# Attention scores in fp32 on groups of 32 rows instead of bf16 pieces on 75 rows, with the rope products moved to GpSimd

### What is the reference?

```python
def _L0_attn_b_ref(x, qkv_w, qkv_b, proj_w, proj_b):        # rope attention, B, N, C = 32, 256, 128
    q, k, v = split(x @ qkv_w.T + qkv_b)                     # (B, 16, 256, 8)
    q, k = _apply_rope(q), _apply_rope(k)
    attn = jax.nn.softmax(jnp.einsum('bhnd,bhmd->bhnm', q, k) * 8 ** -0.5, axis=-1)
    out = jnp.einsum('bhnm,bhmd->bhnd', attn, v)
    return out.transpose(0, 2, 1, 3).reshape(B, N, C) @ proj_w.T + proj_b
# _L1_attn_a_ref: the same without rope.

def _L1_attn_b_ref(queries, keys, values, Wq_w, Wq_b, Wk_w, Wk_b, Wv_w, Wv_b):   # 512 keys, shared by all
    q, k, v = relu(queries @ Wq_w.T + Wq_b), relu(keys @ Wk_w.T + Wk_b), relu(values @ Wv_w.T + Wv_b)
    attn = jax.nn.softmax(jnp.einsum('bhsd,bhtd->bhst', qh, kh) / sqrt(8), axis=-1)
    return transposed(jnp.einsum('bhst,bhtd->bhsd', attn, vh)) + queries
```

### What does the change do?

Heads are laid out so that head h has its 8 depth rows at the start of row group h % 4, and column block h // 4. The operands are fp32, 32 rows per group: rows 0 to 7 data, rows 8 to 30 zero (cleared once, in the first experts layer), row 31 the maximum (q side) times -1 (k side). The scores for the maxima are taken for head h ^ 2 beside the transposed scores of head h, and the two kinds alternate matmul by matmul. The split into pieces and the trips over DRAM are gone: DMAs go from SBUF to SBUF, the maxima as one fp32 transpose. ScalarE copies q and k out of PSUM in all three layers (in rope also their rotated partners), and GpSimd makes the two rope products and the sum. The prologue is one step shorter.

```diff
-PIECES = 3
-STACK = PIECES * PIECES * AD
-M_ROWS = PIECES
+ROWS = 32
+SLOTS = P // ROWS
+M_ROW = ROWS - 1
...
-            o = d * AH + h
+            o = (h % SLOTS) * ROWS + d * (AH // SLOTS) + h // SLOTS
...
+    place = lambda h: (slice((h % SLOTS) * ROWS, (h % SLOTS) * ROWS + M_ROW), h // SLOTS)
+    place_m = lambda h: (slice((h % SLOTS) * ROWS, (h % SLOTS + 1) * ROWS), h // SLOTS)
+    max_col = lambda h: ((h % SLOTS) * (AH // SLOTS) + h // SLOTS) * J
...
-    PIPE = (base - 5, base + NB + 1, *LOOPED, 4)
+    PIPE = (base - 4, base + NB + 1, *LOOPED, 4)
...
-        def scores_max(b, u4, h, m):
+        def scores_max(b, u4, h, m, t):
             k = b * NUN + h * UH + m
-            after(eng, max_done, k + 1 - BACK[h * UH + m])
...
+            rows, g = place(h ^ 2)
+            if t == 0:
+                after(eng, max_done, k + 1 - BACK[h * UH + m])
...
             if cross:
-                x = nc.tensor.matmul(dst[:, :], qs[0:STACK, u4, h, m * P:(m + 1) * P], ks[0:STACK, h, :], start=True, stop=True)
+                nc.tensor.matmul(dst[:, :], qs[rows, u4, g, m * P:(m + 1) * P], ks[rows, g, :], start=True, stop=True).then_inc(sq_ps, 1)
             else:
-                for t in range(J):
-                    x = nc.tensor.matmul(dst[:, t * T:(t + 1) * T], qs[0:STACK, u4, h, t * P:(t + 1) * P], ks[0:STACK, u4, h, :], start=True, stop=True)
-            x.then_inc(sq_ps, 1)
+                x = nc.tensor.matmul(dst[:, t * T:(t + 1) * T], qs[rows, u4, g, t * P:(t + 1) * P], ks[rows, u4, g, :], start=True, stop=True)
+                if t == J - 1:
+                    x.then_inc(sq_ps, 1)
...
-            for t in range(2):
-                c = (2 * m + t) * P
-                kk = ks[0:STACK + M_ROWS, h, c:c + P] if cross else ks[0:STACK + M_ROWS, u4, h, c:c + P]
-                x = nc.tensor.matmul(bank[ST + (h * UH + m) % 2][:, t * T:(t + 1) * T], kk, qs[0:STACK + M_ROWS, u4, h, :], start=True, stop=True)
-            x.then_inc(st_ps, 1)
+            c = (2 * m + t) * P
+            kk = ks[rows, g, c:c + P] if cross else ks[rows, u4, g, c:c + P]
+            x = nc.tensor.matmul(bank[ST + (h * UH + m) % 2][:, t * T:(t + 1) * T], kk, qs[rows, u4, g, :], start=True, stop=True)
+            if t == 1:
+                x.then_inc(st_ps, 1)
...
-                    if live(s + 2):
-                        scores_max(s + 2, (par + 2) % 4, h, m)
-                    if live(s):
-                        scores(s, par, h, m)
+                    for t in range(2):
+                        if live(s + 2) and (t == 0 or not cross):
+                            scores_max(s + 2, (par + 2) % 4, h, m, t)
+                        if live(s):
+                            scores(s, par, h, m, t)
...
-                    nc.tensor.transpose(e.bank_b16[T_BANK][0:MR, 0:P], e.a_mpart[:, v1, :, :].rearrange("p c g -> p (c g)"), e.identb).then_inc(mrow_ps, 1)
+                    nc.tensor.transpose(bank[T_BANK][0:MR, 0:P], e.a_max[:, v1, :], e.ident).then_inc(mrow_ps, 1)
...
+                    nc.scalar.activation(e.a_pre[:, 0, :], bank[Q_BANK][:, 0:T], ACT.Identity, bias=e.bias_col[:, cq + i:cq + i + 1])
+                    nc.scalar.activation(e.a_pre[:, 1, :], bank[Q_BANK][:, T:2 * T], ACT.Identity, bias=e.bias_col[:, C_BQR + i:C_BQR + i + 1]).then_inc(qk_read, 1)
...
-                nc.vector.scalar_tensor_tensor(out=e.a_rot[:, 0, :], in0=src[:, 0:T], scalar=e.bias_col[:, cq + i:cq + i + 1],
-                                               in1=e.konst[:, (K_COSQ, K_COSK)[i]:(K_COSQ, K_COSK)[i] + T], op0=ALU.add, op1=ALU.mult)
...
-                    split(eng, e.a_qk[:, u, i, :], lambda c: e.a_part[:, u, i, c, :], lambda c: e.a_left[:, c, :], part, k * N_STEP, split_done)
...
+                    nc.gpsimd.tensor_tensor(e.a_rot[:, 0, :], e.a_pre[:, 0, :], e.konst[:, cos:cos + T], ALU.mult)
+                    nc.gpsimd.tensor_tensor(e.a_rot[:, 1, :], e.a_pre[:, 1, :], e.konst[:, sin:sin + T], ALU.mult).then_inc(turned, 1)
+                    eng.wait_ge(turned, k + 1)
+                    after(eng, stacked, (b - 1) * (16 * N_READ))
+                    nc.gpsimd.tensor_tensor(e.a_qk[:, v1, i, :], e.a_rot[:, 0, :], e.a_rot[:, 1, :], ALU.add).then_inc(qk_done, 1)
...
-                eng.dma_start(e.bounce_m, e.a_mrow[0:MR, :]).then_inc(mwrote, 16)
-                eng.wait_ge(mwrote, (b + 1) * 16)
-                eng.dma_start(qs[STACK:STACK + M_ROWS, (par + 1) % 4, :, :].rearrange("c h t -> c (h t)"),
-                              e.bounce_m.rearrange("(c g) q -> c (g q)", c=PIECES)).then_inc(mstack, 16)
...
+                for i in range(SLOTS):
+                    eng.dma_start(qs[i * ROWS + M_ROW:i * ROWS + M_ROW + 1, (par + 1) % 4, :, :].rearrange("c g t -> c (g t)"),
+                                  e.a_mrow[i * per:(i + 1) * per, :]).then_inc(mstack, 16)
...
+                    for i in range(SLOTS):
+                        eng.dma_start(to[i * ROWS:i * ROWS + AD, q4, :, :].rearrange("d g t -> d (g t)"),
+                                      e.a_qk[i * ROWS:(i + 1) * ROWS, v1, x, :]).then_inc(stacked, 16)
```

More of the change, by code:

```diff
@@ L89, in shape_constants @@
     sin = np.repeat(np.sin(freqs).T, 2, axis=0)
-    cos, sin = (np.repeat(a, AH, axis=0).astype(np.float32) for a in (cos, sin))
+    cos, sin = (a[depth].astype(np.float32) for a in (cos, sin))
     k[:, K_COSQ:K_COSQ + T] = cos * np.float32(A_SCALE)
@@ L953 @@
 BESIDE = {
-    "rope": dict(values=((1, 0), (3, 0)), group=3, operand=(3, 9), v=6, mrow=4, turn=(6, 10), oT=13, out=2, xT=14, xn=12, stats=(0, 2, 3)),
-    "plain": dict(values=((1, 0), (3, 0)), group=3, operand=(3, 9), v=6, mrow=4, turn=(6, 10), oT=13, out=2, xT=14, xn=5, stats=(0, 2, 3)),
-    "cross": dict(values=((1, 1), (2, 0), (2, 1), (3, 1)), group=3, operand=(4,), v=NONE, mrow=5, turn=(8, 12), oT=14, out=NONE, xT=12, xn=10, stats=(3, 5, 6)),
+    "rope": dict(values=((1, 0), (3, 0)), group=3, operand=(3, 9), v=6, mrow=3, turn=(6, 10), oT=13, out=1, xT=14, xn=12, stats=(0, 2, 3)),
+    "plain": dict(values=((1, 0), (3, 0)), group=3, operand=(3, 9), v=6, mrow=3, turn=(6, 10), oT=13, out=1, xT=14, xn=5, stats=(0, 2, 3)),
+    "cross": dict(values=((1, 1), (2, 0), (2, 1), (3, 1)), group=3, operand=(4,), v=NONE, mrow=3, turn=(8, 12), oT=14, out=NONE, xT=12, xn=10, stats=(3, 5, 6)),
 }
@@ L1065, in pe @@
     def pe(eng):
         before(eng)
-        def scores_max(b, u4, h, m):
+        def scores_max(b, u4, h, m, t):
             k = b * NUN + h * UH + m
-            after(eng, max_done, k + 1 - BACK[h * UH + m])
-            if h == 0 and m == 0:
+            rows, g = place(h ^ 2)
+            if t == 0:
+                after(eng, max_done, k + 1 - BACK[h * UH + m])
+            if t == 0 and h == 0 and m == 0:
                 eng.wait_ge(stacked, (b + 1) * (16 * N_READ))
                 if cross:
-                    eng.wait_ge(kv_stacked, 16 * PIECES * PIECES)
+                    eng.wait_ge(kv_stacked, 16 * SLOTS)
@@ L1081, in scores_max, with scores @@
-            x.then_inc(sq_ps, 1)
-        def scores(b, u4, h, m):
+                x = nc.tensor.matmul(dst[:, t * T:(t + 1) * T], qs[rows, u4, g, t * P:(t + 1) * P], ks[rows, u4, g, :], start=True, stop=True)
+                if t == J - 1:
+                    x.then_inc(sq_ps, 1)
+        def scores(b, u4, h, m, t):
             k = b * NUN + h * UH + m
-            after(eng, exp_done, k - 1)
-            if h == 0 and m == 0:
-                eng.wait_ge(mstack, (b + 1) * 16)
+            rows, g = place_m(h)
+            if t == 0:
+                after(eng, exp_done, k - 1)
+            if t == 0 and h == 0 and m == 0:
+                eng.wait_ge(mstack, (b + 1) * (16 * SLOTS))
@@ L1144, in body @@
                 if h == at["mrow"] and live(s + 1):
-                    eng.wait_ge(msplit, s + 2)
+                    eng.wait_ge(max_done, (s + 2) * NUN)
                     after(eng, out_done, s - 1)
-                    nc.tensor.transpose(e.bank_b16[T_BANK][0:MR, 0:P], e.a_mpart[:, v1, :, :].rearrange("p c g -> p (c g)"), e.identb).then_inc(mrow_ps, 1)
+                    nc.tensor.transpose(bank[T_BANK][0:MR, 0:P], e.a_max[:, v1, :], e.ident).then_inc(mrow_ps, 1)
                 for i in range(NQK):
-                    if h == at["operand"][i] and live(s + 4):
-                        b = s + 4
+                    if h == at["operand"][i] and live(s + 3):
+                        b = s + 3
                         if i == 0:
@@ L1153, in body @@
                         vacated(eng, f"qk{i}", s)
[L1154 removed]
+                        m = nc.tensor.matmul(bank[Q_BANK][:, 0:T], wT[:, (wq, wk)[i], :], xT[:, v1, 1:1 + T], start=True, stop=True)
                         if rope:
[L1156 removed]
+                            m = nc.tensor.matmul(bank[Q_BANK][:, T:2 * T], wT[:, W_BQR + i, :], xT[:, v1, 1:1 + T], start=True, stop=True)
                         m.then_inc(qk_ps, 1)
@@ L1179, in body @@
```

(115 more changed lines are left out.)

93 lines of the change are left out of this document (22 added, 71 removed).

### Where does the old version spend its time?

One profiled execution on the slowest core, in us unless ns is written; L12 is line 12 of the kernel. 1 busy time (PEld: TensorE's weight loads), 2 busy tenths in 40 slices (PEclk: granted clock), 3 DMA queues, 4 the chain that ended last, 5 costly groups with the idle time before them and its releaser, 6 DMA issues.

```text
span 4015.0 us, 94371 instructions
## 1 busy us (share of the span) xinstructions
PE 3756.2 (94%) x28272; PEld 2542.4 (63%) x28272; DVE 2971.7 (74%) x7803; ACT 2183.1 (54%) x4713; POOL 1544.1 (38%) x2997
## 2 busy tenths in 40 slices
PE   6999999799997999998999799999879999999998
PEld 4777777698884656556888655555563444444438
DVE  3777777588876888865888677788548888888855
ACT  4666666333322666664333156666643777777775
POOL 2344344365444555533444444444252122112106
PEclk8999999799996999988999889999986999999999
DMA  4111111122214444431222244444111111111101
GB/s 128 54 42 53 53 42 53 43 78 81 84 64 89 90 93 93 89 67 54 85 84 82 68 94 89 92 95 97 22 25 40 33 34 29 33 34 32 31 9 42
DMA packets 129908, 251.06 MB, mean 63 GB/s; under 512 B 25333, under 2 KB 105117, under 8 KB 105501
## 3 DMA queue, kind: packets, MB, share of 16 engines
q1 hardware_dynamic: 125380, 245.77, 23.8%
q10 hardware_dynamic: 4288, 2.24, 0.2%
HBM read 208.75 MB, written 39.19 MB: 62 GB/s over the span
## 4 chain that ended last, share of the span: by engine, by line
PE 57%; DMA 13%; DVE 4%; issue 3%; SPq 1%; ACT 1%; POOL 1%; DVEq 0%; ACTq 0%; POOLq 0%
PE bank L642 12%; PE bank L1109 10%; DMA bounce_m<-arena 9%; PE bank L1094 9%; PE bank L1077 6%; PE bank L653 6%; PE bank L1080 3%; DMA arena<-bounce_m 2%; PE bank L1154 2%; DVE arena L1274 1%; PE bank L1173 1%; DMA bounce<-arena 1%; SPq L1392 1%; PE bank L228 1%; PE bank L1142 1%
## 5 line engine op out<-in xcount | busy, mean ns | idle before, releaser
L1204 ACT ACTIVATE arena<-bank 128x512 f32<-128x512 f32 x2048 | 1155.4, 597 | 631.5 <-PE bank L1094 604.8
L1276 DVE TENSOR_REDUCE arena<-bank 128x2 f32<-128x512 f32 x1024 | 683.4, 681 | 254.5 <-PE bank L1080 238.9
L1094 PE MATMUL bank<-arena 75*128 75x256 bf16 x4096 | 798.7, 277 | 45.8 <-DMA arena<-bounce_m 39.6
L1274 DVE TENSOR_REDUCE arena<-bank 128x1 f32<-128x512 f32 x1024 | 663.8, 686 | 158.4 <-PE bank L1077 149.5
L1109 PE MATMUL bank<-arena 128*32 128x256 f32 x8192 | 659.4, 398 | 3.3 <-ACT arena L1212 2.8
L642 PE MATMUL bank<-arena,w 128*128 128x256 f32 x2304 | 567.2, 386 | 5.5 <-POOL arena L813 4.1
L1094 PEld LDWEIGHTS bank<-arena 75*128 75x128 bf16 x4096 | 387.7, 99 | 265.5 <-ACT arena L1204 59.1
L193 POOL TENSOR_TENSOR ln_rstd<-ln_var,neg_half 128x2 f32<-128x2 f32 x256 | 179.3, 700 | 800.3 <-DVE ln_var L188 796.9
L696 ACT ACTIVATE arena<-bank 128x512 f32<-128x512 f32 (+1 forms) x320 | 177.9, 556 | 564.1 <-PE bank L642 529.4
L642 PEld LDWEIGHTS bank<-arena,w 128*128 128x128 f32 x2304 | 416.1, 192 | 62.0 <-issue 7.9
L1080 PE MATMUL bank<-arena 72*128 72x256 bf16 x2048 | 416.6, 290 | 34.0 <-DMA arena<-bounce 27.9
(11 more groups left out here) (159 smaller groups left out, 5841.0 us busy)
## 6 DMA issues: line engine op xcount, KB each, us to landing
arena<-bounce_s SPq DMA_DIRECT2D x64, 1024.0 KB, 4.7
arena<-bounce SPq DMA_DIRECT2D x288, 192.0 KB
arena<-bounce SPq DMA_DIRECT2D x576, 64.0 KB
arena<-bounce_f SPq DMA_DIRECT2D x32, 1024.0 KB, 4.6
bounce<-arena SPq DMA_DIRECT2D x160, 192.0 KB, 2.1
x_res<-L_attn_a_x SPq DMA_DIRECT2D x4, 1024.0 KB, 9.8
out<-x_res SPq DMA_DIRECT2D x32, 128.0 KB, 1.7
bounce_m<-arena SPq DMA_DIRECT2D x96, 24.0 KB, 7.8
```

The source lines that it names most:

```text
L1094: x = nc.tensor.matmul(bank[ST + (h * UH + m) % 2][:, t * T:(t + 1) * T], kk, qs[0:STACK + M_ROWS, u4, h, :], start=True, stop=True)
L1204: nc.scalar.activation(weights[:, w0:w0 + 2, :].rearrange("p t q -> p (t q)"), bank[ST + (h * UH + m) % 2][:, :], ACT.Exp).then_inc(exp_do ...
L1274: o = nc.vector.tensor_reduce(e.a_max[:, u, h * J + m:h * J + m + 1], src[:, :], X, ALU.max)
L1276: o = nc.vector.tensor_reduce(e.a_max[:, u, h * J:(h + 1) * J], src[:, :].rearrange("p (t k) -> p t k", k=T), X, ALU.max)
```

### How fast was the old version?

| | us |
|---|---|
| median of 3 runs | 4012.26 (4009.45 to 4013.9) |
| profiled execution | 4016.89 |
| its span | 4015.0 |
| TensorE matmul busy | 3756.2 (94%) |
| VectorE busy | 2971.7 (74%) |
| ScalarE busy | 2183.1 (54%) |
| GpSimd busy | 1544.1 (38%) |

### What was expected?

The prediction took TensorE to bound the three attention stages: 4012 us, plus 810 us for fp32 scores (370 in self-attention, 440 in cross-attention), minus 60 us given back, made 4760 us, range 4400 to 5050 us.

### Faster or slower?

The edit cost 27.1% of the run time.

| | before | after |
|---|---|---|
| median, us | 4010.86 (4007.18 to 4013.9) | 5095.99 (5083.71 to 5110.83) |
| ratio to before | | 1.2708 (95% interval 1.2672 to 1.2743) |
| profiled span, us | 4015.0 | 5093.2 |
| TensorE matmul busy, us | 3756.2 | 4834.1 |
| VectorE / GpSimd busy, us | 2971.7 / 1544.1 | 2930.9 / 1103.3 |

The change made the kernel 27% slower, above the top of the range. The growth of the span, 1078 us, is as large as the growth of TensorE's busy time, 1077.9 us.

What follows compares the result with a forecast made beforehand.

Steps and rivals of the forecast that it cites:

- TensorE bounds the attention stages, and relief for VectorE and a shorter path of the maxima bring little: Rope and cross-attention: TensorE busy 526 of 550 and 831 of 840 us, so relieving other engines doesn't move the end.
- Four score matmuls of a head cost 0.80 us instead of 0.44 us, a cross unit 0.87 us: Attention scores in fp32: 0.36 x 1024 heads = 370 us and 0.43 x 1024 units = 440 us added, all on the path.
- The row that the prediction read: Earlier fp32 matmuls on different row halves: pairs of 256 and 128 columns take 0.85 us, by proportion 1.13 us for 256.
- Shorter staging and one pipeline step less give back 60 us: Three stage starts: a pipeline step less, shorter staging and fewer waits for the bounced maxima return about 60 us.
- The other side, four row groups that stream all the time, 3960 us: Attention scores: four fp32 matmuls cost about what four bf16 do, shorter fills bring about 3960 us; faster was given 0.07.

### Why was the prediction wrong?

The main cause of the measured 1085 us: the scores became fp32 matmuls, which hold their rows four times as long as bf16 ones (0.43 against 0.11 us for 256 columns), on the engine that already set the time, and in the order given only two row groups overlap for most of the time. With the same change but bf16 operands the kernel took 4259.65 us instead of 5095.99, 1.053 times the kernel before instead of 1.271; with those on all 128 rows, where the clock is full and nothing runs side by side, 4010.97 us, 0.994 times.

- *TensorE bounds the attention stages, and relief for VectorE and a shorter path of the maxima bring little.* Right on the whole: with everything of the change except fp32 and row groups the kernel took 4010.97 us, 0.6% below the one before, which took 4030.53 us beside it. But the move of the rope products over ScalarE to GpSimd was put at nothing, and it wasn't free. In that bf16 kernel a rope head took 1.305 us against 1.126 us before, with TensorE waiting 76.4 us for operands in 600 us, while a plain head gained 0.067 us. In the fp32 kernel, with the products back on VectorE and ScalarE's copies gone, the time was 5049.06 us, 47 us less (75 us by the ratios to the kernel before, which was timed beside each), and TensorE's waits for these DMAs fell from 26.7 to 2.5 us. Which of the added steps delays the operands wasn't tested apart.
- *Four score matmuls of a head cost 0.80 us instead of 0.44 us, a cross unit 0.87 us.* Right in mechanism (two row groups overlap, four seldom), too small in size. The time for each exponential grew by 0.472 and 0.370 us in self-attention and by 0.516 us in cross-attention, so by that growth a head costs 0.91 us (rope, with its waits) and 0.81 us (plain), and a unit 0.96 us: 432 us where 370 were forecast, and 528 us where 440 were, 150 us too little in all. In the trace a head alone takes 1.06 us, since entering and leaving the row groups adds 0.1 us each to four steps of 0.21 us, and two heads back to back take 1.28 us. The row that the prediction read, 1.13 us for two overlapping pairs, was near that; the discount from there to 0.80 us was worked out from no row.
- *Shorter staging and one pipeline step less give back 60 us.* This step failed: in its place the time grew by 118 us beyond the steady stages. The stage starts gained next to nothing. The first exponential of the rope stage came at 1258 us, before at 1263 us; the one of plain attention came 510 us after the last of rope, before 498 us, and the one of cross-attention 202 us after the last of plain, before 180 us. From the last exponential of plain attention to the last of cross-attention it took 1669 us, before 1041 us: 628 us more, of which 528 us are the steady price and 100 us the ends. In the first two and last two steps only one kind of score is made, so its matmuls use one row group of four at a time, and the granted clock is 0.50. With a second, unused matmul beside the lone ones the clock was 1.00 there and the kernel took 4985.4 us, 111 us less (141 us by the ratios). The prediction took every fp32 cost at the full clock and had no term for the clock at all.
- *The other side, four row groups that stream all the time, 3960 us.* Didn't come. With two heads issued together eight fp32 matmuls took 1.08 us, near that, but the waits that came with it left 5013.42 us. Even four groups at their measured speed cost 0.54 us a head, more than the 0.44 us of bf16.

The sum as measured: 960 us from the steady stages, 118 us beyond them, together the 1078 us by which the span grew; forecast were 810 - 60 = 750 us. Either miss alone, 150 us in the scores or 178 us in what was to be given back, would have left the time inside the range; both together put it above 5050 us.

### What carries over to other kernels?

On an engine that is busy for 95% of the time, price a change of type first: splitting into bf16 pieces stacked along idle rows put nine products into one matmul, and fp32 on a quarter of the rows has to win back a factor of four by overlap of four groups, where 3.2 was the most that was measured. Check what else runs beside each small matmul, at the ends of the pipeline too, where its partner is missing: there both the overlap and the clock go. And traffic saved on queues that the bounding engine hardly waited for buys little: here the traffic fell from 251 to 144 MB, and TensorE had waited for these DMAs for 87 of 4015 us.

### What did the runs show of the hardware that was not expected?

The granted clock of TensorE was 0.50 (the 1.2 GHz level) in long stretches in which the engine was busy without a gap. It was 0.50 in cross-attention where both fp32 matmuls of a turn stood on the same group of 32 rows (that kernel took 10130.75 us in its one run), and 0.52 there with bf16 pairs on two of the four groups. It was 1.00 there with fp32 pairs on two groups, and 1.00 with bf16 matmuls on all 128 rows. Why the same two groups keep the clock with fp32 and lose it with bf16 stays open. A second matmul whose result is thrown away, beside the lone ones at the ends of cross-attention, made the kernel 111 us faster, at a granted clock of 1.00 instead of 0.50. The Trainium skill, "TensorE: Matmul & The Clock Gate", What's actually happening, gives the half clock as the state of an idle array and the full one as that of a busy engine; here 20 us that were busy throughout stood at 0.50, so for these matmuls the measurement decides.
